# Expert stage written out, rows loaded once and early, first-layer weights at a fixed place

**Trace summary.** How to read it: one execution, slowest core, us unless ns; L and a number is a source line. 1 busy time by engine, 2 the same in 40 slices (tenths; PEclk the granted TensorE clock), 3 DMA queues, 4 the chain that set the end, 5 groups by cost and what they waited for, 6 DMA issues and landing times.

```text
span 364.1 us, 9903 instructions
## 1 busy us (share of the span) xinstructions
PE 315.4 (87%) x2824; PEld 248.1 (68%) x2825; DVE 263.4 (72%) x723; ACT 217.7 (60%) x847; POOL 154.4 (42%) x135
## 2 busy tenths in 40 slices
PE   4998997989999999999862198999999989999980
PEld 3897764668788778888741076767767767777740
DVE  2799755789898888887686748999984645655642
ACT  1449478997978877888540467767634434434320
POOL 8061022235444555444424204354554554645552
PEclk9999999999999999999996579999999999999998
DMA  6940330341414001110107568586622231221110
GB/s 200 362 162 1 121 111 2 130 130 32 146 32 160 30 31 30 29 44 29 45 32 296 162 236 273 162 290 189 202 67 65 58 86 38 70 56 42 43 39 0
DMA packets 27821, 38.56 MB, mean 106 GB/s; under 512 B 3145, under 2 KB 23717, under 8 KB 27653
## 3 DMA queue, kind: packets, MB, share of 16 engines
q1 hardware_dynamic: 22245, 30.94, 26.3%
q0 software_dynamic: 2016, 4.63, 3.7%
q10 hardware_dynamic: 3520, 2.49, 2.4%
HBM read 32.62 MB, written 6.34 MB: 107 GB/s over the span
## 4 chain that ended last, share of the span: by engine, by line
PE 64%; ACT 12%; DVE 10%; issue 4%; DMA 4%; POOL 2%; SPq 1%; ACTq 1%; DVEq 0%; POOLq 0%
PE ps L903 17%; PE ps L915 16%; PE ps L839 9%; PE ps L805 8%; ACT WALL L641 7%; PE ps L818 3%; PE ps L758 2%; PE ps L775 2%; PE ps L738 2%; ACT WALL L395 2%; DVE ptl L1109 2%; ACT hid L705 2%; DMA stage<-in_L_ffn_w_dram 2%; PE ps L789 1%; DMA WALL<-in_L_xattn_Wk_dram 1%
## 5 line engine op out<-in xcount | busy, mean ns | idle before, releaser
L903 PE MATMUL ps<-fxh,WALL 128*128 128x128 f16 x736 | 95.1, 224 | 2.7 <-issue 1.0
L641 ACT ACTIVATE WALL<-ps,nb 128x77 f32<-128x77 f32 x256 | 79.1, 364 | 21.1 <-DVE nb L1035 21.1
L705 ACT ACTIVATE hid<-ps,b1c 128x128 f32<-128x128 f32 x184 | 52.6, 371 | 56.5 <-PE ps L903 53.5
L903 PEld LDWEIGHTS ps<-fxh,WALL 128*128 x736 | 66.3, 99 | 26.5 <-issue 6.4
L578 POOL TENSOR_TENSOR hl<-hid,hh 128x1024 f16<-128x1024 f32 x23 | 50.1, 2180 | 77.3 <-DVE hh L1194 77.3
L903 PE MATMUL ps<-fxl,WALL 128*128 128x128 f16 x368 | 74.0, 222 | 0.0
L915 PE MATMUL ps<-WALL,hh 128*128 x184 | 69.3, 381 | 1.9 <-DVE yo L1180 1.8
L560 POOL TENSOR_TENSOR WALL<-WALL,rz 128x1232 f32<-128x1232 f32 x16 | 36.0, 2249 | 66.2 <-DVE rz L1096 66.2
L641 ACT ACTIVATION_READ_ACCUMULATOR WALL<-ps,nb 128x1 f32 x256 | 62.5, 245 | 0.0
L915 PE MATMUL ps<-WALL,hl 128*128 x184 | 49.8, 273 | 0.0
L805 PE MATMUL ps<-WALL,xth 128*128 128x462 f16 (+1 forms) x192 | 48.5, 336 | 0.4 <-ACT WALL L641 0.4
(11 more groups left out here) (143 smaller groups left out, 578.2 us busy)
## 6 DMA issues: line engine op xcount, KB each, us to landing
stage<-in_L_ffn_w_dram SPq DMA_DIRECT2D x16, 1024.0 KB, 5.6
ra<-rowbuf SPq DMA_DIRECT2D x23, 130.0 KB
rb<-rowbuf SPq DMA_DIRECT2D x23, 130.0 KB, 2.1
WALL<-in_x_dram SPq DMA_DIRECT2D x4, 512.0 KB, 10.5
xr<-in_x_dram ACTq DMA_DIRECT2D x16, 128.0 KB, 2.0
WALL<-in_L_xattn_Wq_dram SPq DMA_DIRECT2D x1, 1024.0 KB, 9.4
WALL<-in_L_xattn_Wv_dram SPq DMA_DIRECT2D x1, 1024.0 KB, 10.8
WALL<-in_L_xattn_Wo_dram SPq DMA_DIRECT2D x1, 1024.0 KB, 12.5
```

The source lines that it names most:

```text
L641: ins = act.activation(probs[:, par, h * KEYS:(h + 1) * KEYS], S[g][:, (h - h0) * KEYS:(h - h0 + 1) * KEYS], ACT.Exp, bias=nb[:, h:h + 1], ...
L705: ins = act.activation(hid[:, par, cc, :], ps[2 + 2 * par + g][:, c * P:(c + 1) * P], ACT.Gelu, bias=b1c[:, bass.ds(e * FC + cc, 1)], scal ...
L903: ins = pe.matmul(dst, part_of(e_in, q * WE + k * F + c * P, P), r[:, par, k, :], start=(k == 0 and i == 0), stop=(k == DK - 1 and i == 2))
```

**Old kernel.**

| quantity | value |
|---|---|
| time, median of 3 | 366.26 us (366.24 to 366.65) |
| profiled execution: its time / its span | 365.94 us / 364.1 us |
| PE busy | 315.4 us (87%) |
| DVE busy | 263.4 us (72%) |
| ACT busy | 217.7 us (60%) |
| POOL busy | 154.4 us (42%) |
| L903 PE, first layer, 1104 matmuls of 128 columns | 224 and 222 ns mean each |
| L915 PE, second layer, 184 wide and 184 narrow | 381 and 273 ns mean each |
| L578 POOL, low part of the hidden tile | 2180 ns mean |
| L1180 DVE, last operation of a tile | 1142 ns mean |
| L402 DVE, low part of a piece of weights | 2096 ns mean |
| a 1024 KB piece of weights, issue to landing | 5.6 us |

**Reference program.**

```python
# x: (2, 1024, 256); w1: (8, 256, 1024); w2: (8, 1024, 256)
x = x + tanh(g_xattn[0]) * cross_attention(layernorm(x), ctx, ind, Wq, Wk, Wv, Wo)
h0 = layernorm(x)
expert_id = argmax(h0 @ wr + br)
h = gelu(h0 @ w1[e] + b1[e])          # e = expert_id of the token
y = h @ w2[e] + b2[e]
x = x + tanh(g_ffn[0]) * y
```

**Patch.** All steps of the expert stage are written out instead of partly looped. Each tile's rows are loaded once, three tiles ahead, into a ring of eight, and serve layernorm and residual. From tile 2 on, a DMA copies the tile's high first-layer weights (512 KB) inside on-chip memory to one of two fixed places, `w1c`, from which PE reads them. Every engine holds the expert table in three registers. The bias and the residual are added to the row ahead of the matmul's result. PE does a tile's transposes between the blocks 5 and 6 of its step. The output has four buffers instead of two; the last tile's low part is made by DVE in halves. The rest of the diff is the declaration of the semaphores, and the same register in ACT's body.

```diff
+    RING = 8
+    OUTS = 4
+    SEMS = 4
+    AHEAD = 3
+    COPIED = 2
...
-        ids = sb("ids", [P, 2, 1], I32)
+        ids = sb("ids", [P, NT, 1], I32)
...
-        GROUP = 4
-        DIGITS = GROUP + 2
-        QP = -(-(NT + FLAG) // GROUP)
-        assert NE ** DIGITS < 2 ** 24
-        epad = sb("epad", [P, GROUP * QP + DIGITS], F32)
-        qacc = sb("qacc", [P, 2, QP], F32)
+        DIGITS = 8
+        QP = -(-NT // DIGITS)
+        assert NE ** DIGITS <= 2 ** 24
...
         b2t = sbi("b2t", [P, NE, D], F32)
-        ra = sbi("ra", [P, 2, RW], F32)
-        rb = sbi("rb", [P, 2, RW], F32)
+        rr = sbi("rr", [P, RING, RW], F32)
         xnf = sbi("xnf", [P, 2, D], F32)
         fxh = sbi("fxh", [P, 2, DK, P], F16)
         fxl = sbi("fxl", [P, 2, DK, P], F16)
         hid = sbi("hid", [P, 2, FC, P], F32)
         hh = sbi("hh", [P, 2, FC, P], F16)
         hl = sbi("hl", [P, 2, FC, P], F16)
-        yb = sbi("yb", [P, D], F32)
-        yt = sbi("yt", [P, D], F32)
-        yo = sbi("yo", [P, 2, D], F32)
+        yo = sbi("yo", [P, OUTS, D], F32)
+        w1c = sbi("w1c", [P, 2, WE], F16)
...
-        def fsteps(eng, body):
-            for s in range(FPEEL):
-                body(s, s % GROUP)
-            with eng.Fori(FPEEL // GROUP, NT // GROUP) as q:
-                for r in range(GROUP):
-                    body(GROUP * q + r, r)
-            for s in range(NT - NT % GROUP, NT + FLAG):
-                body(s, s % GROUP)
+        def fsteps(body):
+            for s in range(NT + FLAG):
+                body(s, s % 2)
 
         PAD_SPLIT = (3, 5)
         FIRST = 4
 
         def fhas(s, lag):
-            return not isinstance(s, int) or 0 <= s - lag < NT
+            return 0 <= s - lag < NT
+
+        def experts(eng):
+            regs = [eng.value_load(qtab[0:1, q:q + 1], min_val=0, max_val=NE ** DIGITS - 1) for q in range(QP)]
+            return lambda t: regs[t // DIGITS] // NE ** (t % DIGITS) % NE
...
-            def load_rows(t, buf, sems):
-                r = sp.value_load(rtab[0:1, bass.ds(t, 1)], min_val=0, max_val=NE * CAP)
-                if isinstance(t, int) and t == 0:
-                    sp.wait_ge(padded, 16 * (PAD_SPLIT[1] + 1))
-                    sp.wait_ge(pool_padded, 16 * (NE - PAD_SPLIT[1]))
-                    for i in range(ROWS):
-                        sp.wait_ge(row_free[i], 16 * (T // ROWS))
-                sp.dma_start(buf, rowbuf[bass.ds(r, P), :]).then_inc(sems, 16)
-            for t in range(FIRST):
-                wait(sp, f_xn, t - 1)
-                load_rows(t, ra[:, t % 2, :], ld_ra[t % 2])
+            for i in range(ROWS):
+                sp.wait_ge(row_free[i], 16 * (T // ROWS))
+            sp.wait_ge(padded, 16 * (PAD_SPLIT[1] + 1))
+            sp.wait_ge(pool_padded, 16 * (NE - PAD_SPLIT[1]))
+
+            def load_rows(t):
+                r = sp.value_load(rtab[0:1, t:t + 1], min_val=0, max_val=NE * CAP)
+                sp.dma_start(rr[:, t % RING, :], rowbuf[bass.ds(r, P), :]).then_inc(ld_r[t % SEMS], 16)
+            for t in range(AHEAD):
+                load_rows(t)
                 if t in (1, 2):
                     load_piece(EARLY + t - 1)
-
-            def fbody(s, quad):
-                par = quad % 2
-                if not isinstance(s, int) or FIRST <= s + 1 < NT:
-                    wait(sp, f_xn, s)
-                    load_rows(s + 1, ra[:, 1 - par, :], ld_ra[1 - par])
-                if fhas(s, 4):
-                    t = s - 4
-                    wait(sp, f_yo, t - 1)
-                    wait(sp, f_id, t - 1)
-                    load_rows(t, rb[:, par, :], ld_rb[par])
-                if isinstance(s, int) and s - 1 in AT_FSTEP and AT_FSTEP[s - 1] + 2 < NP:
+            sp.wait_ge(tabs_ok, 1)
+            expert = experts(sp)
+
+            def copy_high(t):
+                if t < FPEEL:
+                    sp.wait_ge(w_hi, HIGHS * (2 * expert(t) + 1))
+                wait(sp, f_h, 2 * (t - 1) if t >= COPIED + 2 else 0)
+                sp.dma_start(w1c[:, t % 2, :], wflat[:, 0:(NE - 1) * EXP + WE][:, bass.ds(expert(t) * EXP, WE)])                    .then_inc(w_cp[t % 2], 16)
+
+            def fbody(s, par):
+                if s + AHEAD < NT:
+                    sp.wait_ge(f_xn, s + 1)
+                    wait(sp, f_yo, s + AHEAD - RING + 1)
+                    load_rows(s + AHEAD)
+                if s - 1 in AT_FSTEP and AT_FSTEP[s - 1] + 2 < NP:
                     load_piece(AT_FSTEP[s - 1] + 2)
-            fsteps(sp, fbody)
+                if COPIED <= s < NT:
+                    copy_high(s)
+            fsteps(fbody)
...
+            for d in range(DIGITS):
+                pool.memset(epow[:, :, d:d + 1], float(NE ** d)).then_inc(consts, 1)
...
-            def fbody(s, quad):
-                par = quad % 2
-                if fhas(s, 2):
+            def fbody(s, par):
+                if 0 <= s - 2 < NT - 1:
                     t = s - 2
                     pool.wait_ge(f_hh, t + 1)
                     wait(pool, f_y, t - 1)
                     pool.tensor_tensor(hl[:, par, :, :], hid[:, par, :, :], hh[:, par, :, :],
                                        ALU.subtract).then_inc(f_hl, 1)
                 if fhas(s, 5):
-                    pool.wait_ge(f_id, s - 5 + 1)
-                    pool.wait_ge(f_yo, s - 5 + 1)
+                    t = s - 5
+                    pool.wait_ge(f_id, t + 1)
+                    pool.wait_ge(f_yo, t + 1)
                     pool.sem_inc(passed, 1)
-                    pool.indirect_dma_start(outf[:, :], bass.IndirectOffsetOnAxis(ids[:, 1 - par, :], 0),
-                                            yo[:, 1 - par, :], None, bounds_check=NTOK - 1,
-                                            oob_is_err=False).then_inc(f_sc[1 - par], 16)
-            fsteps(pool, fbody)
-            for i in range(2):
-                pool.wait_ge(f_sc[i], 16 * ((NT + 1 - i) // 2))
+                    pool.indirect_dma_start(outf[:, :], bass.IndirectOffsetOnAxis(ids[:, t, :], 0),
+                                            yo[:, t % OUTS, :], None, bounds_check=NTOK - 1,
+                                            oob_is_err=False).then_inc(f_sc[t % OUTS], 16)
+            fsteps(fbody)
+            for i in range(OUTS):
+                pool.wait_ge(f_sc[i], 16 * ((NT + OUTS - 1 - i) // OUTS))
...
-            packed = [None]
+            expert = experts(pe)
 
             def part_of(e, at, n):
                 return wflat[:, at:at + (NE - 1) * EXP + n][:, bass.ds(e * EXP, n)]
 
-            def fbody(s, quad):
-                par = quad % 2
-
-                if quad == 0:
-                    group = s // GROUP
-                    packed[0] = pe.value_load(qtab[0:1, bass.ds(group, 1)], min_val=0,
-                                              max_val=NE ** DIGITS - 1)
-
-                def e_of(digit):
-                    return packed[0] // NE ** digit % NE
-                if fhas(s, 1):
-                    t = s - 1
+            def turned(t, k):
+                if k == 0:
                     pe.wait_ge(f_xn, t + 1)
                     wait(pe, f_xl, t - 1)
+                ins = pe.transpose(ps[t % 2][:, k * P:(k + 1) * P], xnf[:, t % 2, k * P:(k + 1) * P], ident[:, :])
+                if k == DK - 1:
+                    ins.then_inc(f_xt, 1)
+
+            def fbody(s, par):
+                if fhas(s, 0) and not fhas(s, 2):
                     for k in range(DK):
-                        ins = pe.transpose(ps[1 - par][:, k * P:(k + 1) * P], xnf[:, 1 - par, k * P:(k + 1) * P],
-                                           ident[:, :])
-                    ins.then_inc(f_xt, 1)
-
-
+                        turned(s, k)
                 if fhas(s, 4):
-                    t = s - 4
-                    e_out = e_of(quad)
-                    if isinstance(s, int) and s < FPEEL:
+                    e_out = expert(s - 4)
+                    if s < FPEEL:
                         pe.wait_ge(w_lo, 2 * e_out + 2)
-                    pe.wait_ge(f_hl, t + 1)
-                    wait(pe, f_yo, t - 1)
+                    wait(pe, f_yo, s - 4 - 1)
                 if fhas(s, 2):
-                    t = s - 2
-                    e_in = e_of(2 + quad)
-                    if isinstance(s, int) and s < FPEEL:
+                    e_in = expert(s - 2)
+                    if s < FPEEL:
                         pe.wait_ge(w_lo, 2 * e_in + 1)
-                    pe.wait_ge(f_xl, t + 1)
-                    wait(pe, f_ge, 2 * (t - 1))
+                    if s - 2 >= COPIED:
+                        pe.wait_ge(w_cp[par], 16 * ((s - COPIED) // 2))
+                    pe.wait_ge(f_xl, s - 2 + 1)
                 for c in range(FC):
+                    half, low = c // (FC // 2), c % (FC // 2)
                     if fhas(s, 2):
-                        hb = ps[2 + 2 * par + c // (FC // 2)]
```

(150 more changed lines are left out.)

**Estimate beforehand.** The prediction took PE to bound the kernel where the change acts. Late steps 3.2 us, early steps 1.2 us and the end 3.7 us sum to 8.1 us, so 366.3 becomes 358.2 us, range 353 to 363 us.

**Outcome.** Slower: a run takes 2.8% more time than it did.

The changed kernel takes 377.05 us (median of 4 runs, 373.85 to 378.87) against 366.45 us before (4 runs, 366.24 to 367.96). The ratio is 1.028, with a 95% interval of 1.023 to 1.032: the change makes the kernel slower by 10.6 us. The profiled execution took 376.11 us and spans 374.0 us; the one of before spans 364.1 us.

A forecast was written before the change was run, and what follows sets the result against it.

The forecast's parts named there:

- The copy: Early steps: 0.5 MB more a step raises DMA share to about 0.9; could lose 12 us (371 us); slower chance 0.06.
- The late steps: Twelve steps from 270.44 to 342.53 us: about half of each 0.5 us gap won back, 0.27 us each, 3.2 us.
- The early steps: Eight steps before the late ones, while weights are split and DVE is busy: 0.15 us won each, 1.2 us.
- The end: Last output tiles: four buffers remove a 2.13 us scatter wait, last low part on DVE helps too; 3.7 us won.
- The doubled row loads: Row loads of the expert stage: off the path, so removing the doubled loads gains nothing.
- The sum: Whole kernel: all gains together 8.1 us, so 366.3 becomes 358.2 us.

**Why the prediction was wrong.**

**The main cause of the outcome** is the place of the copy in the SP engine's queue. While weights were still loaded, each tile's 512 KB copy of its first-layer weights was issued behind a 1 MB piece of weights (0.7 to 0.8 us behind it in six of seven cases), landed after 6.7 us (median in that stretch), and was needed within one step of about 5.9 us. So PE stood still for six of the seven copies, 12.7 us in all: 4.8 us for the first, 2.55 and 2.20 us for the last two. The kernel took 377.05 us; with the copies left out and all else changed it took 365.32 us; with every copy kept but issued ahead of the piece, 364.94 us. That one swap of two DMA issues is worth 12.1 us, and with it PE waited at most 0.3 us for copies.

**The copy** is the step that failed. The prediction gave it no term in the sum. It named it as the strongest way to be slower, 12 us lost and 371 us, worked out only that the mean DMA share would rise to 0.9, and gave any slower outcome a chance of 0.06. The loss had the size it named (11.7 us), but the step failed because a mean share says whether the bytes fit, not when one transfer lands. The deadline had to be read: issue behind a piece of 5.6 us, half as many bytes more, needed one step later. The measured share was 0.74 from 221 to 277 us; from 221 to 235 us it was 0.89 in the slow kernel and 0.92 in the fast one with the copy ahead. The mechanism was also named too broadly: it was not only copies and weights landing late, but one order that made both late. With the copies made and unused, the kernel still took 370.27 us; pieces took 8.2 us to land and ACT waited 19.1 us for them, though about 2 us of this run's lateness were there ahead of the expert stage and stay unexplained.

**The clock** was no term either. Behind the wait of 4.8 us PE's granted clock was 0.50 for 4.0 us, which is 1.2 of 2.4 GHz, and the blocks (one wide matmul to the next) came every 1.28 us instead of 0.66 us. Three blocks so cost 1.9 us more (3 x 0.62, an estimate). It was 0.51 once more, from 272.40 to 275.60 us, 1 us behind the wait of 2.20 us, which by the same spacing is another 1.5 us or so. With the copies left out it was 1.00 from 221 to 343 us, so this loss follows from the waits. The Trainium skill, "TensorE: Matmul & The Clock Gate", Part 1, calls the throttled state the default, which activity releases; the trace agrees in that the clock was 0.71 over the 4.8 us in which PE stood still, 0.50 behind them, and 0.99 again from 231.12 to 235 us, while PE worked. Not every wait was followed by a fall: from 263.50 to 266.00 us, behind the wait of 2.55 us, it was 1.00.

**The late steps**, 0.27 us won in each of twelve. Between tiles 9 and 20 the step went from 6.09 us to 5.86 us, 0.23 us less. The direction and nearly the size were right, but by another balance. The fixed weights and the transposes inside the stream were together worth more than forecast: they took PE to its floor of 5.50 us (eight blocks of 0.66 us and 0.22 us of transposes), which the prediction had worked out and which was measured once the layernorm operation stood first on DVE. In the changed kernel that operation stood behind the output's two, met POOL's subtraction, took 1.54 us instead of 0.41 us, and PE's transposes waited for it, which made each step 0.36 us longer. The prediction didn't follow the new order on DVE to the transposes at block 5. Moving that operation forward alone took the kernel from 377.05 us to 369.96 us (3.6 us between the profiled executions). This gain and the 12.1 us of the swapped issues were each measured alone; a kernel with both wasn't run.

**The early steps**, 0.15 us won in each of eight. By the starts of GELU they lost 7.3 us between tiles 2 and 8 (15.3 us late against the kernel before, less 8.0 us), from the copies. Nor was the small gain there without them: with the copies left out the kernel was about 2.0 us late at tile 2 and 2.7 us at tile 8.

**The start of the stage** was taken as unchanged. It began 2.1 us later (first rows issued at 207.35 us against 205.25 us), for the larger part through a shorter table: DVE finished 0.35 us earlier, began a long operation on the weights at 201.81 us, 0.24 us ahead of POOL's last padding scatter, and the scatter took 2.87 us instead of 0.96 us. With DVE held for about 0.7 us longer, in the kernel that copies from tile 12 on, the scatter took 0.96 us again, the first rows were issued 1.2 us earlier, and the time fell from 364.06 to 362.09 us. The other 0.7 us of the late start is not explained.

**The end**, 3.7 us won. From the start of the last GELU to the end of the span it is 14.5 us instead of 16.0 us, so 1.5 us were won. The wait of 2.13 us for a scatter is gone, but a new one stands there: the second layer of the last tile waits for a free result bank, which DVE frees only after that tile's halves, so that its matmuls start at 363.04 us, right after the output operation of 362.41 to 362.91 us, and run alone for 2.79 us. The chain that ended last shows it (start us, us):

```profile
362.41 0.50 DVE yo L1179
362.91 0.13 issue
363.04 2.79 PE ps L925 x16
```

This is read from the chain of waits and wasn't tested.

**The doubled row loads** were called off the path, and no run speaks against it, but none undid that part alone.

**The sum** was too large even without the fault in the queue. With the copies left out or put in front, the kernel took 365.32 and 364.94 us, above the 363 us at the top of the stated range: the start came late, the early steps gained nothing, and the late steps and the end gained less than forecast.

**What to carry to other kernels.**

A transfer with a deadline one step away goes in front of the bulk in its queue, and its landing time is worked out with what was issued just before it; the mean DMA share doesn't say that. An operation moved on one engine is to be followed to everyone that waits for it, and to what runs beside it on VectorE and GpSimd. A part that gets shorter can still lose time: ask which operation now starts earlier, and ahead of what.

**What the runs showed of the hardware.**

One wide VectorE operation (two inputs in on-chip memory, 2.28 us) that began 0.24 us ahead of a scatter issued from GpSimd stretched the issue from 0.96 us to 2.87 us; begun 0.45 us behind it, it did nothing to it. In the other direction a `tensor_scalar` of 128x256 f32 in on-chip memory took 1.54 us beside GpSimd's subtraction and ended 0.15 us after it, instead of 0.41 us. The Trainium skill, "SBUF — State Buffer", section "SBUF: two separate sides", describes the pair of ports that the two engines share as an exclusive lock, held for a whole instruction by whichever starts first; on VectorE's side this is for operations in a two-port mode, and for those with two inputs in on-chip memory against a GpSimd operation that reads there. Both measurements agree with it in that the order of the starts decided, and that the one that came second ended only behind the other's end: the `tensor_scalar` 0.15 us behind it, the scatter's issue 0.83 us behind it. One case shows no such wait: the wide VectorE operation that began while a scatter was being issued took 2.29 us, its usual time.

With the copies' source and destination both in on-chip memory, 512 KB landed after 2.9 us at best, 3.8 us in the median of all 21 and 9.7 us at worst. With copies behind the pieces in one queue, pieces took 8.2 us instead of 5.4 us without copies, copies 6.7 us, and POOL's scatters 5.6 us instead of 2.9 us. With the copies in front, over the same stretch, these were 6.3, 3.8 and 3.1 us.
